# Weighted sums of a head pair as plain float32 products on two column halves, with the softmax begun two heads ahead

**Profiler page.** How to read it: one execution, slowest core, us unless ns; L and a number is a source line. 1 busy time by engine, 2 the same in 40 slices (tenths; PEclk the granted TensorE clock), 3 DMA queues, 4 the chain that set the end, 5 groups by cost and what they waited for, 6 DMA issues and landing times.

```text
span 4988.6 us, 70780 instructions
## 1 busy us (share of the span) xinstructions
PE 4173.5 (84%) x22492; PEld 3622.8 (73%) x22492; DVE 3342.3 (67%) x7821; ACT 2540.9 (51%) x6407; POOL 559.8 (11%) x806
## 2 busy tenths in 40 slices
PE   5778888898888898888898888898888898888886
PEld 4667777777777777777777777777777777777764
DVE  3676676766676666776666776666776666776652
ACT  3555555555555555555555555555555555555532
POOL 0001110111110111110111110111110111110110
PEclk7999999999999999999999999999999999999987
DMA  4000000000000000000000000000000000000000
GB/s 154 4 11 13 10 12 9 7 12 12 9 12 5 10 12 12 9 12 3 12 12 12 9 12 3 12 12 12 9 10 5 12 12 12 9 10 5 11 10 6
DMA packets 33338, 67.57 MB, mean 14 GB/s; under 512 B 4192, under 2 KB 12384, under 8 KB 32384
## 3 DMA queue, kind: packets, MB, share of 16 engines
q1 hardware_dynamic: 33152, 65.81, 4.3%
HBM read 57.31 MB, written 8.49 MB: 13 GB/s over the span
## 4 chain that ended last, share of the span: by engine, by line
PE 37%; DVE 29%; ACT 17%; issue 15%; POOL 1%; DVEq 0%; ACTq 0%; DMA 0%; POOLq 0%; SPq 0%
PE ps_b L400 5%; PE ps_m L392 4%; PE ps_b L409 4%; PE ps_p L431 4%; ACT probs L778 4%; PE ps_m L409 3%; DVE neg_max L1066 3%; PE ps_p L392 3%; ACT qk L768 2%; PE ps_m L400 2%; PE ps_m L557 2%; DVE qk L1089 2%; DVE probs L1074 2%; ACT qk L769 2%; DVE qk L1088 2%
## 5 line engine op out<-in xcount | busy, mean ns | idle before, releaser
L778 ACT ACTIVATE probs<-ps_s,neg_max 128x256 f32<-128x256 f32 x1024 | 477.1, 472 | 990.6 <-DVE neg_max L1066 990.1
L1066 DVE TENSOR_REDUCE neg_max<-ps_s 128x2 f32<-128x512 f32 x512 | 348.9, 681 | 303.1 <-PE ps_s L444 299.5
L431 PE MATMUL ps_p<-ha,w_wqkv 128*128 128x256 f32 x2048 | 498.7, 387 | 3.5 <-DVE v L1093 2.2
L784 ACT ACTIVATE probs_t<-ps_t 128x512 fp32r<-128x512 f32 x512 | 304.9, 596 | 367.8 <-PE ps_t L384 365.1
L384 PE MATMUL ps_b<-masks,tmp_back 128*128 128x128 f32 x768 | 140.5, 312 | 383.6 <-DVE tmp_back L1043 311.0
L384 PE MATMUL ps_t<-masks,probs 128*128 128x128 f32 x2048 | 352.8, 300 | 128.8 <-DVE probs L1074 124.4
L464 PE MATMUL ps_o<-probs_t,v 128*128 128x256 f32 x2048 | 393.3, 321 | 58.9 <-DVE probs_t L1079 54.6
L431 PEld LDWEIGHTS ps_p<-ha,w_wqkv 128*128 128x128 f32 x2048 | 379.8, 194 | 52.6 <-DVE v L1093 3.5
L1088 DVE TENSOR_TENSOR qk<-ps_p,qk 64x256 fp32r<-64x256 f32 x512 | 216.5, 423 | 297.4 <-ACT qk L769 285.0
L384 PEld LDWEIGHTS ps_t<-masks,probs 128*128 128x128 f32 x2048 | 265.5, 153 | 196.3 <-DVE probs L1074 174.0
L384 PEld LDWEIGHTS ps_b<-masks,tmp_back 128*128 128x128 f32 x768 | 96.6, 159 | 421.0 <-DVE tmp_back L1043 320.0
(11 more groups left out here) (206 smaller groups left out, 9245.0 us busy)
## 6 DMA issues: line engine op xcount, KB each, us to landing
adj<-in_adj SPq DMA_DIRECT2D x32, 440.0 KB, 4.2
xa<-in_x SPq DMA_DIRECT2D x32, 256.0 KB, 2.6
mod_rows<-mod_rows_scratch SPq DMA_DIRECT2D x32, 256.0 KB, 3.6
out<-tmp_back SPq DMA_DIRECT2D x32, 256.0 KB, 2.1
w_w<-in_w SPq DMA_DIRECT2D x4, 1024.0 KB, 11.0
g_msa<-mod_rows_scratch SPq DMA_DIRECT2D x32, 128.0 KB, 2.9
cond_row<-in_cond SPq DMA_DIRECT2D x32, 128.0 KB, 3.4
tmp<-in_w_mod SPq DMA_DIRECT2D x13, 256.0 KB, 2.7
```

The costliest lines, as they stand in the source:

```text
L431: last = mm(bank_p[:, c, :], w["wqkv"][:, kk, c * INNER + k * P:c * INNER + k * P + P], ha[:, kk, :], start=(kk == 0), stop=(kk == 1))
L778: last = go(probs[:, hd % 2, tt, :], ps_s[:, tt * TOK:(tt + 1) * TOK], ACT.Exp, bias=neg_max[:, hd % 2, tt:tt + 1], accum_out=row_sum[:, h ...
L1066: V.tensor_reduce(neg_max[:, hd % 2, :], ps_s[:].rearrange("p (a b) -> p a b", a=2), AX.X, ALU.max, negate=True).then_inc(max_ready, 1)
```

**Starting point.**

- time, median of 3 runs: 4994.01 us (4993.36 to 4995.53)
- the profiled execution: 4990.81 us, span 4988.6 us
- TensorE (PE) busy: 4173.5 us, 84% of the span
- VectorE (DVE) busy: 3342.3 us, 67%
- ScalarE (ACT) busy: 2540.9 us, 51%
- GpSimd (POOL) busy: 559.8 us, 11%
- chain that ended last, by engine: PE 37%, DVE 29%, ACT 17%, issue 15%
- mean granted clock of TensorE: 0.928

**Task.**

```python
def _attention(x, W_qkv, W_out, b_out):
    qkv = x @ W_qkv
    q, k, v = jnp.split(qkv, 3, axis=-1)
    q = q.reshape(Bq, Tq, HEADS, DH)          # HEADS, DH = 16, 64
    k = k.reshape(Bq, Tq, HEADS, DH)
    v = v.reshape(Bq, Tq, HEADS, DH)
    scale = DH ** (-0.5)
    attn = jnp.einsum('bqhd,bkhd->bhqk', q, k) * scale
    attn = jax.nn.softmax(attn, axis=-1)
    out = jnp.einsum('bhqk,bkhd->bqhd', attn, v).reshape(Bq, Tq, INNER)
    return out @ W_out + b_out
```

**Patch.** The probabilities and v are no longer split: each is copied once by ScalarE as plain float32. The weighted sums of two heads go to partitions 0 to 63 and 64 to 127 of one output, by products with 64 weight columns each, and one ScalarE copy moves the output to o_t. The scores of a pair of heads are computed together into two banks, and ps_o is now the first half of the first of them. So the weighted sums wait until the exponentials of the next pair have read it, and the scores wait for the copy of o. Maximum, exponential and normalisation run two heads ahead of the transposition. za has its own tile, and the projections of the next row are placed at other heads. Scores are still made from split operands. The setup code and the start of the first row are changed to match and are left out here.

```diff
-PROJ_USES = [("qk", 0), ("v", 0), ("qk", 1)]
+PROJ_USES = [("qk", 0), ("qk", 1), ("v", 0)]
...
-        za = ha
+        za = sb("za", [P, TT, DIM])
         stat_a = sb("stat_a", [P, TT, 6])
         mv_a = sb("mv_a", [P, TT, 2])
         var_a = sb("var_a", [P, TT])
         rstd_a = sb("rstd_a", [P, TT])
         cols_a = sb("cols_a", [P, 2, DC])
 
-        qk = sb("qk", [P, 3, 3, TOK], F32R)
-        v = sb("v", [P, 2, TT, GH, 2, DH], F32R)
-        neg_max = sb("neg_max", [P, 2, TT])
-        row_sum = sb("row_sum", [P, 2, TT])
-        row_rec = sb("row_rec", [P, 2, TT])
+        qk = sb("qk", [P, 4, 3, TOK], F32R)
+        v = sb("v", [P, 2, TT, GH * DH])
+        neg_max = sb("neg_max", [P, 4, TT])
+        row_sum = sb("row_sum", [P, 4, TT])
+        row_rec = sb("row_rec", [P, 4, TT])
         probs = sb("probs", [P, 2, TT, TOK])
-        probs_t = sb("probs_t", [P, 2, 2, TT, TOK], F32R)
+        probs_t = sb("probs_t", [P, 2, TT, TOK])
...
-        ps_s = ctx.enter_context(nc.psum_tensor("ps_s", [P, 512], F32))
+        ps_s = ctx.enter_context(nc.psum_tensor("ps_s", [P, 2, 512], F32))
         ps_t = ctx.enter_context(nc.psum_tensor("ps_t", [P, 512], F32))
-        ps_o = ctx.enter_context(nc.psum_tensor("ps_o", [P, 512], F32))
         ps_p = ctx.enter_context(nc.psum_tensor("ps_p", [P, 512], F32))
         ps_m = ctx.enter_context(nc.psum_tensor("ps_m", [P, 2, 512], F32))
         ps_b = ctx.enter_context(nc.psum_tensor("ps_b", [P, 2, 512], F32))
+
+        ps_o = ps_s[:, 0, 0:TOK]
...
-            def scores(hd, i):
-
-                pe.wait_ge(proj_copied, proj_at("qk", hd // 2, i))
-                h = qk[:, hd % 3]
-                for tt in range(TT):
-                    cut = slice(tt * P, tt * P + P)
-                    mm(ps_s[:, tt * TOK:(tt + 1) * TOK], h[:, 0, cut], h[:, 1, :], start=True, stop=False)
-                    last = mm(ps_s[:, tt * TOK:(tt + 1) * TOK], h[:, 0, cut], h[:, 2, :], start=False, stop=True)
+            def scores(pair, i):
+
+                pe.wait_ge(proj_copied, proj_at("qk", pair, i))
+                if pair or later(i):
+                    pe.wait_ge(probs_ready, i * HEADS + 2 * pair)
+                if pair > 1 or later(i):
+                    pe.wait_ge(o_copied, i * PAIRS + pair - 1)
+                for k in range(2):
+                    h = qk[:, pair % 2 * 2 + k]
+                    for tt in range(TT):
+                        cut = slice(tt * P, tt * P + P)
+                        mm(ps_s[:, k, tt * TOK:(tt + 1) * TOK], h[:, 0, cut], h[:, 1, :], start=True, stop=False)
+                        last = mm(ps_s[:, k, tt * TOK:(tt + 1) * TOK], h[:, 0, cut], h[:, 2, :], start=False, stop=True)
                 last.then_inc(scored, 1)
 
             def turn_probs(hd, i):
@@ -450,19 +456,19 @@
                     pe.wait_ge(probs_copied, i * HEADS + hd)
                 turn(ps_t[:].rearrange("p (a b) -> p a b", a=2), probs[:, hd % 2]).then_inc(probs_turned, 1)
 
-            def weigh(pair, i):
+            def weigh(pair, i, pre):
 
                 grp = pair // 2
                 if pair % 2 == 0:
                     pe.wait_ge(proj_copied, proj_at("v", grp, i))
-                if pair or later(i):
-                    pe.wait_ge(o_copied, i * PAIRS + pair)
-                for hd in (2 * pair, 2 * pair + 1):
-                    pe.wait_ge(probs_copied, i * HEADS + hd + 1)
-                    for part in range(2):
-                        for kt in range(TT):
-                            last = mm(ps_o[:, hd % 2 * TOK:(hd % 2 + 1) * TOK], v[:, grp % 2, kt, hd % GH].rearrange("p a b -> p (a b)"),
-                                      probs_t[:, hd % 2, part, kt, :], start=(part + kt == 0), stop=(part + kt == 2))
+                if pair + 1 < PAIRS or pre:
+                    pe.wait_ge(probs_ready, i * HEADS + 2 * pair + 3)
+                pe.wait_ge(probs_copied, i * HEADS + 2 * pair + 2)
+                for kt in range(TT):
+                    for h in range(2):
+                        at = (2 * pair + h) % GH * DH
+                        last = mm(ps_o[h * DH:(h + 1) * DH, :], v[:, grp % 2, kt, at:at + DH], probs_t[:, h, kt, :],
+                                  start=(kt == 0), stop=(kt == 1))
                 last.then_inc(weighted, 1)
...
-                if front:
-                    proj("qk", 1, i)
                 for hd in range(HEADS):
                     if front:
                         turn_probs(hd, i)
-                        if hd + 1 < HEADS:
-                            scores(hd + 1, i)
-                        elif pre:
+                        if hd % 2 == 0 and hd + 2 < HEADS:
+                            scores(hd // 2 + 1, i)
+                        elif hd == 14 and pre:
                             scores(0, i + 1)
                     run_mid(hd + 1)
                     if front:
                         if hd % 2 == 1 and (hd + 3) // 2 < PAIRS:
                             proj("qk", (hd + 3) // 2, i)
+                        if hd == 13 and pre:
+                            proj("qk", 0, i + 1)
                         if hd == 15 and pre:
                             proj("v", 0, i + 1)
                         if hd % 2 == 1:
-                            weigh(hd // 2, i)
+                            weigh(hd // 2, i, pre)
                         if hd % 4 == 2 and hd // 4 + 1 < GROUPS:
                             proj("v", hd // 4 + 1, i)
-                        if hd == 13 and pre:
+                        if hd == 12 and pre:
                             prelude(i + 1)
                         if hd == 14 and pre:
-                            proj("qk", 0, i + 1)
+                            proj("qk", 1, i + 1)
...
                 if kind == "qk":
-                    for hd in (2 * k, 2 * k + 1):
-                        r = hd % 2 * DH
-                        go(qk[0:DH, hd % 3, 0:2, :], bank_p[r:r + DH], ACT.Copy)
-                        last = go(qk[DH:, hd % 3, 2, :], bank_p[r:r + DH, 1, :], ACT.Copy)
+                    for h in range(2):
+                        r, hd = h * DH, k % 2 * 2 + h
+                        go(qk[0:DH, hd, 0:2, :], bank_p[r:r + DH], ACT.Copy)
+                        last = go(qk[DH:, hd, 2, :], bank_p[r:r + DH, 1, :], ACT.Copy)
+                    last.then_inc(qk_high, 1)
                 else:
-                    for kt in range(TT):
-                        last = go(v[:, k % 2, kt, :, 0, :], bank_p[:, kt].rearrange("p (h d) -> p h d", d=DH), ACT.Copy)
-                last.then_inc(proj_high, 1)
+                    go(v[:, k % 2], bank_p, ACT.Copy).then_inc(proj_copied, 1)
 
             def exps(hd, i):
                 act.wait_ge(max_ready, i * HEADS + hd + 1)
                 for tt in range(TT):
-                    last = go(probs[:, hd % 2, tt, :], ps_s[:, tt * TOK:(tt + 1) * TOK], ACT.Exp,
-                              bias=neg_max[:, hd % 2, tt:tt + 1], accum_out=row_sum[:, hd % 2, tt:tt + 1])
+                    last = go(probs[:, hd % 2, tt, :], ps_s[:, hd % 2, tt * TOK:(tt + 1) * TOK], ACT.Exp,
+                              bias=neg_max[:, hd % 4, tt:tt + 1], accum_out=row_sum[:, hd % 4, tt:tt + 1])
                 last.then_inc(probs_ready, 1)
 
-            def high_probs(hd, i):
+            def copy_probs(hd, i):
                 act.wait_ge(probs_turned, i * HEADS + hd + 1)
-                go(probs_t[:, hd % 2, 0], ps_t[:].rearrange("p (a b) -> p a b", a=2), ACT.Copy).then_inc(probs_high, 1)
+                go(probs_t[:, hd % 2], ps_t[:].rearrange("p (a b) -> p a b", a=2), ACT.Copy).then_inc(probs_copied, 1)
 
             def copy_o(pair, i):
                 act.wait_ge(weighted, i * PAIRS + pair + 1)
                 if pair == 0 and later(i):
                     act.wait_ge(pe_mid, step_at(PE_MID, "attn_proj", i - 1))
-                for k in range(2):
-                    last = go(o_t[k * DH:(k + 1) * DH, pair, :], ps_o[DH:, k * TOK:(k + 1) * TOK], ACT.Copy)
-                last.then_inc(o_low, 1)
+                go(o_t[:, pair, :], ps_o, ACT.Copy).then_inc(o_copied, 1)
...
                 run_back(0)
                 for hd in range(HEADS):
                     if front:
-                        if hd == 0:
-                            copy_proj("qk", 1, i)
-                        high_probs(hd, i)
-                        if hd + 1 < HEADS:
-                            exps(hd + 1, i)
+                        copy_probs(hd, i)
+                        if hd + 2 < HEADS:
+                            exps(hd + 2, i)
                         elif pre:
-                            exps(0, i + 1)
+                            exps(hd + 2 - HEADS, i + 1)
                     run_steps(MID_AT, mids, hd + 1)
                     if front:
                         if hd % 2 == 1 and (hd + 3) // 2 < PAIRS:
                             copy_proj("qk", (hd + 3) // 2, i)
+                        if hd == 13 and pre:
```

(106 more changed lines are left out.)

**Outcome.** Run time went up by 1.8%.

The changed kernel takes 5085.51 us, median of 4 runs (5077.74 to 5094.42), against 4994.2 us for the kernel before: a ratio of 1.0183, 95% interval 1.0166 to 1.0201. It is 91 us slower; the forecast was 4745 us, 249 us faster. The profiled execution took 5085.11 us.

The account below looks back on a forecast made before the run. The prediction took TensorE and VectorE to be last in turns. From 4994 us it took 305 us of waits and added 75 us for float32 products, 4764 us, lowered to 4745 us for possible overlap; range 4590 to 4900 us.

Parts of the forecast that it names:

- waits of TensorE for VectorE shrink by 305 us: TensorE's waits for VectorE: turns and weighted sums give back 179 us, the normalised tile 125 us, about 305 us together.
- the float32 products cost 75 us more: Weighted sums: eight float32 products take 1.89 us against about 1.6 us, 0.3 us more per pair, 75 us in all.
- save 165 us if the halves overlap: Weighted sums: column halves running together take about half of 1.89 us, saving some 165 us; held somewhat less likely.
- the three places that the prediction named: TensorE's waits for VectorE: normalised tile 311.0 us, turns 124.4 us, inside the weighted sums 54.6 us; 490 us together.
- The reason given for the largest: Normalised tile, reached late in VectorE's queue: 14% less work there takes 40% off the 311 us wait, 125 us.
- The sum: Whole kernel: 4994 - 305 + 75 = 4764 us, lowered to 4745 us for the chance of overlap.
- The way to the other side: Bank shared by output and scores: mutual waits cost TensorE 307 us plus 75 us, about 5070 us; slower overall: 0.08.

**Why the prediction was wrong.**

The prediction said: waits of TensorE for VectorE shrink by 305 us, the float32 products cost 75 us more (or save 165 us if the halves overlap), so 4745 us. The kernel took 5085.51 us for 4994.2 us before, a ratio of 1.0183 (1.0166 to 1.0201).

**The main cause.** TensorE now stands still in front of the scores for 562.6 us in 190 waits; before it was 9.2 us. In the old order the scores of a pair were issued two and three heads after the projection of its q and k. The new order computes the scores of both heads of a pair together and two heads ahead, and so asks for them one head after the projection. The prediction gave this wait no term. In that time TensorE has only the weighted sums (1.08 us) and a turn (0.60 us) to issue, beside the steps of other stages that happen to stand there. The answer takes longer: ScalarE's exponentials, its copies of q and k (1.97 us), then VectorE's low halves (1.73 us). TensorE runs in order, so everything behind the scores waits too, though it is ready.

Four runs bear on this:
- With the plain float32 products alone, in the old order and with a bank of its own for o, the kernel took 4843.95 us. The rest of the change, its order, its shared bank and the moved projections of the next row, therefore cost 242 us.
- With only the issue of the scores moved behind a step of the graph attention, it took 4885.2 us, 200 us less than the changed kernel, and the waits at the scores were 170.1 us. This one move shows the cause: it takes back more than the 91 us lost.
- With only the signal between ScalarE and VectorE given per head, which shortens the answer a little, it took 4967.39 us, 118 us less.
- With the projection made one head earlier it took 5076.69 us, no real gain. The waits at the scores fell to 44 us, nearly all for the copy of o, but the projection had been the work that filled the time before the weighted sums, and those now waited 324.1 us, for ScalarE's copy of the probabilities; 182.2 us more were waited in front of the projections of v. So "the projection comes too late" is not the cause by itself. There are two answers to wait for in each pair, and the work that can be put in front of them did not suffice in that order.

**Step by step.**

*The waits of TensorE for VectorE shrink by 305 us.* They shrank by more: from 490 us to 107 us in the three places that the prediction named (66.1 us for the normalised tile, none for the turns, 41.1 us for the weighted sums, the last now for ScalarE). The reason given for the largest was only half of it. It was said to follow from VectorE's lighter load. With the products alone VectorE lost about the same load (604 us less busy), and that wait stayed at 287.6 us for 311.0; it was 66.1 us only in the new order. Since TensorE already stood still for the scores, part of these waits may only have been spent elsewhere: when the scores' waits were taken away, this one grew to 144.4 us.

*The float32 products run one after the other and cost 75 us more, or save 165 us if the two halves overlap.* The halves do overlap: eight products on them take 1.08 us, where eight float32 products of the same width on the whole array take 1.89 us. The chance of this had been put at somewhat under a half. But the saving did not follow, because both prices were read from durations that contain an overlap. The prediction counted the old pair as twice the 0.82 us of four products; where no wait broke them, eight took 1.30 us. A group of the kernel before that nothing broke, with the rows around it:

```profile
183.83 1.99 PE L431 MATMUL ps_p<-ha,w_wqkv 128*128 128x256 f32 x8 [0.40 <-DVE v L1093]
185.47 1.30 PE L464 MATMUL ps_o<-probs_t,v 128*128 128x256 f32 x8
186.61 0.60 PE L400 MATMUL ps_m<-h_mid,w_w 128*128 128x256 f32 x2
```

From the start of the last product of the projection to the start of the first one behind the weighted sums, unbroken pairs at the full clock took 1.17 us before (median of 35) and 1.32 us after (median of 187). That is 0.15 us more a pair, by estimate some 40 us in all: the forecast direction, half its size. The busy time of the group fell by 115 us (393.3 to 278.4 us), but with the products alone TensorE's whole busy time fell by only 9 us; what they won was waiting, 47 us of it in front of the weighted sums. The Trainium skill, "TensorEngine Tiling (Array Packing)", Key Properties, says that tiles operate independently and that different tiles can execute in parallel; the trace agrees, by these 1.08 us. The same section says that a change of tiling mode drains TensorE. The weight loads of this group were held 126.2 us in 254 cases without a wait that the profile names, 0.5 us each, which fits that rule but does not prove it.

*The sum left out a term.* This is the step that failed. The sum put nothing for a wait in front of the scores, and that wait takes 562.6 - 9.2 = 553 us more. All other waits together fell by 495 us, so TensorE's idle time grew by 59 us (815.1 to 873.8 us). Its busy time grew by 36 us (4173.5 to 4209.5 us). Together that is the 95 us by which the span grew. The growth of the busy time goes with the clock. The granted clock was 0.57 in the 4 us behind a wait of 2.5 us, near the lower of its two levels (1.2 of 2.4 GHz), and eight products of the step there took 3.57 us instead of 1.89. These products and two more groups of the graph attention were busy 344.4 us for 264.0 us before, and 267.0 us again when the scores were moved behind a step. The rows are of the kernel after, where the kernel before has 123.3, 80.2 and 60.5 us:

```profile
L563 PE MATMUL ps_m<-vbd,g_mid 80*128 80x64 f32 x1024 | 141.1, 299 | 0.0
...
L543 PE MATMUL ps_m<-kbd,tmp 128*128 128x160 f32 x512 | 109.2, 373 | 0.1
L393 PE MATMUL ps_m<-w_w_self,tmp 128*128 128x256 f32 x256 | 94.1, 534 | 0.0
```

The mean granted clock is no lower than before all the same (0.933 for 0.928): the lower level lasted 679 us for 723 us before, but TensorE was busy in 533 us of it for 477 us.

*The way to the other side was a ring through the bank that output and scores share, at 1.2 us a pair.* A time of this size came, 5085 us for 5070 us, but not by that way. In every wait at the scores of the run, the last low half of q and k ended later than the copy of o, which had ended 1.4 us or more before the scores started. The shared bank did not end these waits, and the number came near by luck. It may be the next limit: with the projection one head earlier, the copy of o ended 35 waits in front of the scores, 43.2 us. Whether a kernel with its own bank for o in the new order would be faster was not tried; it would need one bank more than the eight that both kernels use.

**What stays open.** Whether running two heads ahead gains anything at all: with the scores moved it takes 4885 us, without it 4844 us. The new order with the old split products was not run, so the 242 us is the cost of the order given the new products. How the 42 us between 4885 and 4844 us divide between the waits that are left, the shared bank and the moved projections was not separated.

**What to carry to other kernels.**

Count, for each operand of an in-order engine, how much of its own work lies between asking for it and using it, and compare with the other engines' chain of answers; a change that runs one chain further ahead often brings another one closer. Look up every new pair of asking and using in the diff, not only the waits that the old profile lists: the wait that decided here was 9.2 us before. When a wait is removed by moving work, ask what that work was covering. And judge a cheaper group by the idle and busy time of the whole engine: here the busy time of one group fell by 107 us and that of the engine by 9 us, since its instructions overlap.

**What the runs showed of the hardware.**

Products with 64 weight columns on the two column halves ran in twos. In the median group of the kernel after, the two halves start 0.007 us apart and the next two 0.21 us later, as far apart as two float32 products on the whole array (0.216 us); eight take 1.08 us for 1.89 us. The first of them starts 0.31 us after the last product on the whole array, and the next on the whole array 0.31 us after the last of them, so part of the gain is lost at the two ends. The kernel got this from issuing the halves in turn, in plain float32, with weights of 64 columns. The split (fp32r) products before started 0.12 us apart on the whole array, so the two ways to make a pair's eight products cost nearly the same (1.17 and 1.32 us).

A wait of TensorE can cost more than its length. Behind a wait of 2.5 us the granted clock was 0.57 for 4 us, and behind one of 4.38 us it was 0.50 for the next 2 us; there the weighted sums took 1.98 us instead of 1.08, and the products ran at about half speed.
